# The last store of a two-layer LoRA kernel, split by tokens over two issuing engines

## What was changed

The store of the last 256 columns of tile 14 is cut into two of 64 tokens each (64 KB). SyncE issues that of partitions 0 to 63, ScalarE that of partitions 64 to 127, each after its own wait on `s_last_read`. Both raise `s_st_last`, so SyncE's wait on it goes from 16 to 32.

```diff
+        last = OUT0 + HALF - SIDE
+
+        def store_last_columns(engine, tokens):
+            engine.dma_start(out[2 * B - 2, tokens, last + CUT:D], o_sb[tokens, 0, CUT:WIDE]).then_inc(s_st_last, 16)
+
@@ in the program of SyncE
-            last = OUT0 + HALF - SIDE
             sp.wait_ge(s_c12, B)
             sp.dma_start(out[2 * B - 2, :, OUT0 + HALF:last + CUT], o_sb[:, 0, SIDE:CUT]).then_inc(s_st12, 16)
             sp.wait_ge(s_last_read, 1)
-            sp.dma_start(out[2 * B - 2, :, last + CUT:D], o_sb[:, 0, CUT:WIDE]).then_inc(s_st_last, 16)
-            sp.wait_ge(s_st_last, 16)
+            store_last_columns(sp, slice(0, P // 2))
+            sp.wait_ge(s_st_last, 32)
@@ in the program of ScalarE, at its end
             act.wait_ge(s_c12, B)
             store_side(act, TPB * B - TPB, s_st12)
+            act.wait_ge(s_last_read, 1)
+            store_last_columns(act, slice(P // 2, P))
```

## The computation

```python
# first layer: adapter_id picks one LoRA pair for each batch
base = jnp.einsum('bsi,oi->bso', x, weight) + bias
low = jnp.einsum('bsi,bri->bsr', x, a_sel)
delta = jnp.einsum('bsr,bor->bso', low, b_sel)
y = base + scale[:, None, None] * delta
# second layer: y goes in
weights, selected = jax.lax.top_k(jnp.einsum('bsd,ed->bse', y, gate_w), 2)
weights = jax.nn.softmax(weights, axis=2)
w_full = jnp.sum(jax.nn.one_hot(selected, 8) * weights[..., None], axis=2)
low = jnp.einsum('bsd,erd->ebsr', y, lora_A)
lora_out = jnp.einsum('ebsr,eor,bse->bso', low, lora_B, w_full)
out = x + jnp.einsum('bsd,od->bso', y, base_w) + base_b + 2.0 * lora_out
```

## The kernel as it stood

| | us |
|---|---|
| median of 3 runs | 344.04 (343.94 to 344.5) |
| the profiled execution's own time | 343.72 |
| its span in the profile | 341.8 |
| PE busy in the span | 338.0 (99%) |
| DVE busy | 228.3 (67%) |
| ACT busy | 99.0 (29%) |
| DMA queue q1 (SyncE's stores and loads) | 44.87 MB, 38.8% of 16 engines |
| DMA queue q10 (ScalarE's) | 1.50 MB, 1.3% |

### Its profile

How to read it: one execution, slowest core, us unless ns; L and a number is a source line. 1 busy time by engine, 2 the same in 40 slices (tenths; PEclk the granted TensorE clock), 3 DMA queues, 4 the chain that set the end, 5 groups by cost and what they waited for, 6 DMA issues and landing times.

```text
span 341.8 us, 5195 instructions
## 1 busy us (share of the span) xinstructions
PE 338.0 (99%) x1898; PEld 310.9 (91%) x1898; DVE 228.3 (67%) x572; ACT 99.0 (29%) x228; POOL 95.5 (28%) x98
## 2 busy tenths in 40 slices
PE   8999999999999999999999999999999999999996
PEld 8999999999999998899899899899889989989986
DVE  4998898965975678746655763782772864666543
ACT  5554103042051241334223322322221322322110
POOL 2002603721971953230320140060060051032000
PEclk9999999999999999999999999999999999999999
DMA  7851588273184499252151042044035026013002
GB/s 249 289 205 62 166 308 267 78 294 151 62 225 94 157 343 396 80 137 94 61 174 65 28 157 116 2 144 153 3 114 187 0 79 209 13 61 115 0 31 94
DMA packets 21885, 46.70 MB, mean 137 GB/s; under 512 B 5067, under 2 KB 12619, under 8 KB 21604
## 3 DMA queue, kind: packets, MB, share of 16 engines
q1 hardware_dynamic: 21074, 44.87, 38.8%
q10 hardware_dynamic: 786, 1.50, 1.3%
HBM read 29.10 MB, written 16.64 MB: 134 GB/s over the span
## 4 chain that ended last, share of the span: by engine, by line
PE 99%; DVE 0%; issue 0%
PE ps L1132 40%; PE ps L1050 26%; PE ps L1066 14%; PE ps L1041 8%; PE ps L1096 6%; PE ps L1078 2%; PE ps L1022 1%; PE ps L1110 1%; PE ps L1092 1%; PE ps L1113 0%; PE ps L1075 0%; DVE o_sb L1014 0%; PE ps L1106 0%; DVE ones L729 0%
## 5 line engine op out<-in xcount | busy, mean ns | idle before, releaser
L1050 PE MATMUL ps<-wf_hl,wc_hl 128*128 128x456 f32 (+1 forms) x504 | 89.1, 339 | 0.0
L1050 PEld LDWEIGHTS ps<-wf_hl,wc_hl 128*128 128x128 f32 x504 | 82.6, 188 | 6.3
L1066 PEld LDWEIGHTS ps<-g,x 128*128 128x128 f32 x384 | 47.4, 188 | 0.7
L1066 PE MATMUL ps<-g,x 128*128 128x264 f32 x384 | 47.7, 283 | 0.0
L1132 PE MATMUL ps<-back,s 128*128 128x456 f32 x186 | 43.5, 369 | 0.0
L510 POOL TENSOR_TENSOR x_raw<-x_raw 128x512 f32<-128x512 f32 x8 | 12.6, 1578 | 95.2 <-DVE x L267 95.2
L1132 PEld LDWEIGHTS ps<-back,s 128*128 128x128 f32 x186 | 34.3, 188 | 4.5
L746 DVE SCALAR_TENSOR_TENSOR bsum<-wf_hl,bc,bsum 128x456 f32<-128x456 f32 (+1 forms) x48 | 35.5, 787 | 0.5 <-DVE tmp L827 0.2
L1132 PE MATMUL ps<-back,x 128*128 128x456 f32 x144 | 34.5, 375 | 0.0
L264 ACT ACTIVATE s<-x_raw 128x512 fp32r<-128x512 f32 x32 | 18.3, 624 | 45.2 <-POOL x_raw L514 42.8
L267 DVE TENSOR_TENSOR s<-x_raw,s 128x512 fp32r<-128x512 f32 x32 | 26.2, 855 | 7.5 <-ACT s L264 7.3
(11 more groups left out here) (110 smaller groups left out, 449.9 us busy)
## 6 DMA issues: line engine op xcount, KB each, us to landing
x_raw<-xT SPq DMA_DIRECT2D x8, 1024.0 KB, 5.0
back<-t_dram SPq DMA_DIRECT2D x7, 912.0 KB, 11.0
t_dram<-stg SPq DMA_DIRECT2D x2, 2280.0 KB, 7.6
out<-o_sb SPq DMA_DIRECT2D x16, 256.0 KB, 2.0
out<-o_sb SPq DMA_DIRECT2D x15, 228.0 KB, 2.1
wc_raw<-wc SPq DMA_DIRECT2D x6, 512.0 KB, 3.3
c_st<-p_dram SPq DMA_DIRECT2D x42, 72.5 KB, 2.4
wf_raw<-wf SPq DMA_DIRECT2D x5, 580.0 KB, 5.1
```

Source lines behind the costliest of these rows:

```text
L1050: ins = pe.matmul(block_sums(q, b), wc_hl[q % 2][:, a, k * P:(k + 1) * P], wf_moving[b][:, m, k, :], start=(k == 0 and n == 0), stop=(k == ...
L1066: ins = pe.matmul(ps[CONV_BANK[h]][:, 0:CW], x[:, 2 * h + i % 2, a, i // 2, :], g[:, m, i, :], start=(i == 0 and n == 0), stop=False, skip ...
```

## A guess before measuring

The prediction took a serial sequence of latencies at the tail to set the end. It summed 344.04 us, minus 0 to 0.1 us, plus 0 to 0.1 us, to about 344.0 us, range 343.7 to 344.4 us.

## Measured

The edit hardly moved the run time (+0.21%).

With the last store split the kernel takes 344.62 us (median of 14 runs) against 343.88 us for the kernel before (14 runs beside them). The ratio is 1.0021, 95% interval 1.0012 to 1.0029: slower by 0.72 us (0.41 to 1.0 us, the interval times 343.88 us). One of the 14 runs took 863.25 us and is not in the ratio.

A forecast was written before the change was run, and what follows sets the result against it.

The forecast's parts named there:

- where it acts: At the kernel's tail, behind the last VectorE addition (339.09 us), a serial sequence of latencies; both issues start at about 339.55 us.
- the part of the 1.8 us that was held fixed: In the last store's landing, 1.2 us of issue, start and completion, which each half pays in full.
- The hoped-for gain of up to 0.1 us: In the last store's 0.56 us of packets, two queues feeding in parallel may take half of about 0.24 us ramp and skew.
- the second store: ScalarE's half at the tail: slower issue (0.36 against 0.33 us) and landing (1.9 against 1.8 us), up to 0.1 us lost.
- The strongest way to end slower: At the last store, the halves collide; 0.56 us of packets and 0.1 us of slower landing come on top; slower: chance 0.04.

## Looking back

### Why the prediction of no change was wrong

**The measured outcome and its main cause.** The split made the kernel 0.72 us slower (344.62 for 343.88 us, ratio 1.0021, interval 1.0012 to 1.0029), where 344.0 us and no change were forecast. The main cause is that the halves are stores of 64 partitions, which start late alone and later still when two are issued together. One such half stored alone, with no other store beside it, took 0.55 us to issue in place of 0.33 us, its first packets came 1.19 us after the issue in place of 0.77 us, and its last 1.61 us after it in place of 1.33 us, though it moved half the bytes. With both halves at once, the later one was through at 1.89 us. With the same bytes split over the same two engines by columns, so that each store kept 128 partitions, the last packet was through at 1.40 us and the kernel took 344.19 us (ratio 1.0009, 1.0 to 1.0018). In the tail, from issue to the end of the span, one token half alone cost 0.16 us (SyncE's) or 0.19 us (ScalarE's), the two token halves together 0.48 us, and the two column halves 0.11 us. So 0.37 us of the 0.48, good to about 0.1 us, went with the shape; the rows of the column halves are also shorter, 512 in place of 1,024 bytes. Another 0.2 us of the 0.72 lies outside the span and came with each of the three kernels in which ScalarE issued a store of the last columns, with either shape (below). The ratios of the two splits overlap; it is the tails that tell them apart.

**Right: where it acts.** The prediction put the whole effect in the latency behind the last VectorE addition. In the profiled executions that addition starts at 339.12 and 339.09 us, and both halves are issued at 339.57 and 339.58 us, as the whole store was at 339.55 us.

**Wrong: the part of the 1.8 us that was held fixed.** The sum took 1.2 us of the landing for issue, start and completion and let each half pay them as the whole store did. That is the step that failed. These latencies are not independent of shape: the wait before the first packet grew by about 0.4 us (6 slices of 0.07 us; in windows with finer slices from 0.82 to 1.20 us). The hoped-for gain of up to 0.1 us from feeding two queues and from fewer rows for each had to come out of 0.56 us of packets; the half alone did move its packets in 0.42 us, but at 66 ns a row in place of 46, and its last packet was through 0.28 us later than the whole store's. A row ahead of the prediction's window hinted at it: in the kernel before, a DMA from `bsum` to `tmp` of 64 partitions and 4,640 bytes each has 0.55 us where most stores of 128 partitions have 0.33 to 0.43 us (timeline of the kernel before, 93.5 to 94.8 us), and first moved data 1.19 us after its issue:

```profile
93.80 0.55 SPq L375 DMA_DIRECT2D tmp<-bsum  x1
```

It is a hint and no more: it copies from one on-chip tile to another, with rows more than four times as long, and the copy of 16 partitions at the same line of the kernel took 0.51 us to issue and first moved data 1.15 us after its issue. The prediction took its issue times from the stores next to the change (0.33 and 0.36 us), all of 128 partitions, and from none of the changed shape.

**Undersized: the second store.** Up to 0.1 us was allowed for two stores at the same moment, from a pair of 100 and 28 KB that landed in 1.8 and 1.9 us. ScalarE's half landed in 2.0 us alone and in 2.3 us beside SyncE's: 0.3 us. With two column halves the second landed 0.2 us after the first. The landings of the 100 and 28 KB hid this, because the second store had about a quarter of the bytes. Its packets started late too: from 338.55 us, where SyncE's began, to 338.74 us the kernel before has 62 packets of SyncE's queue and 1 of ScalarE's.

The order in which the two stores started fits a statement of the Trainium skill. Perfetto Trace Analysis, section "DMA Instruction — HWDGE (DVE, Sync)", says that one descriptor generator is shared, is locked for one sequencer at a time, and that the profiled interval of an issue includes the wait for the lock. The trace agrees in part: the first 49 packets seen were all SyncE's, with none of ScalarE's. But ScalarE's issue took 0.59 us beside the other and 0.57 us alone, so no lock wait of 0.3 us shows in its interval, and that the generator causes the lag is not shown here.

**Left out: what lies outside the span.** The sum had no term for it, and took the end of the kernel to move with the landing. An execution's own time, taken by the device, is longer than its span from first to last recorded event: by 2.12 us (mean) with the token halves on both engines, 2.12 us with ScalarE's half alone and 2.09 us with the column halves: 35 runs, 2.06 to 2.18 us. It is longer by 1.92 us in the kernel before, 1.95 us with SyncE's half alone and 1.93 us with both token halves on SyncE: 54 runs, 1.86 to 2.03 us. So 0.2 us came with a store of the last columns issued by ScalarE, with either shape. With the 0.48 us of the tail this makes 0.68 of the 0.72 us, and with the column halves 0.11 and 0.17 make 0.28 of 0.31 us. What the chip does in these 0.2 us, and whether they lie ahead of the span or after it, no row shows.

**The strongest way to end slower** was said to be the second half's packets moving only after the first's, 344.7 us. That the time came close to it (344.62 us) is luck: SyncE's half was itself late (its first packet at 1.19 us in place of 0.77), ScalarE's rows began while SyncE's were moving (31 packets of the one queue and 13 of the other between 341.0 and 341.15 us), and 0.2 us lay outside the span. The judgement that the earlier pair excluded any loss of this kind was wrong, since that pair had neither the shape nor the size.

**Not explained.** With the two token halves issued in turn by SyncE the tail was 0.78 us longer (342.8 - 339.77 against 2.25 us) and the ratio gave 0.93 us, interval 0.58 to 1.3 us, not more than the interval allows. Why 64 partitions take the slow way is open: with only 32 or only 96 tokens of the last columns stored by SyncE (one run each, on another chip) the issue took 0.33 us and the first packet came 0.77 us after it, as with 128.

### What to carry to other kernels

When a store is the last thing in a kernel, its time is mostly waiting (0.77 us before the first packet, then 0.56 us of packets, out of 1.8 us to landing): splitting it shortens only the packets, and can lengthen the waits. Before costing a split, find a DMA of the same new shape in the trace and read its issue duration and its empty slices; do not take them from neighbours of another shape. If a split is wanted for another reason, cutting by columns kept 128 partitions and cost 0.11 us of tail where cutting into 64 tokens cost 0.48 us. Compare the time with the span as well: issuing a last store on ScalarE went with 0.2 us here that no row of the trace shows.

### What the runs showed of the hardware

- A store of 64 partitions issued in 0.55 us on SyncE (0.57 us on ScalarE) and first moved data 1.19 us after its issue; stores of 32, 96 and 128 partitions of the same 1,024-byte rows issued in 0.33 us and moved data after 0.77 us (32 and 96: one run each). A row took 46 ns on the DMA engines with 128 partitions, 58 ns with 96, 66 ns with 64 and 62 ns with 32.
- Where ScalarE issued a store of the last columns, beside SyncE's or alone, the execution's own time was 2.06 to 2.18 us longer than its span (35 runs); where SyncE issued them all, it was 1.86 to 2.03 us longer (54 runs).
- Two stores issued 0.01 us apart on SyncE and ScalarE did not start together: ScalarE's landed 0.2 us later than SyncE's with 128 partitions (1.9 and 1.7 us), and 0.3 us later than it did alone with 64 (2.3 and 2.0 us). The Trainium skill, DMA: Bandwidth & Descriptors, section "Issuing engines are not separate DMA queues", says that issuing on several engines at once saves only the sequencer's time; the trace agrees, in that two halves took 0.63 us from start to start on one engine and about 0.3 us on two, and the split never beat the whole store.
- The last issue came at anything between 339.26 and 340.54 us in the profiled executions of kernels that are alike up to there. A tail of this length is to be compared from its own issue, not by the ends of two spans.
